# A macaron transformer layer on eight cores: second layer norm turned by DMA transposes, new host layouts, load queues, statistics and engine orders

## The chip, the cores and the metric

The kernel runs on the eight cores of one Trainium2 chip. Each core computes one sequence of 1024 tokens by itself; nothing is exchanged between them. The metric is the device time in microseconds of the slowest core, for one launch.

## The reference, cut to what matters

```python
# x: 8 sequences (one per core) of L=1024 tokens, E=256; H=16 heads of D=16; hidden size 768
def layernorm(x): return (x - mean(x)) / sqrt(var(x) + 1e-5)
def ffn(x):       # int32 weights / 127
    return (silu(x @ w_gate.T) * (x @ w_up.T)) @ w_down.T
def attention(x):
    q, k, v = split(x @ qkv_w + qkv_b, 3)
    q, k = elu(q) + 1, elu(k) + 1                 # per head
    context = einsum('hld,hlde->hle', q, cumsum(einsum('hld,hle->hlde', k, v), axis=l))
    norm    = einsum('hld,hld->hl', q, cumsum(k, axis=l))
    return (context / (norm + 1e-6)) @ out_w + out_b
x = x + 0.5 * ffn(layernorm(x))
x = x + attention(layernorm(x))
x = x + 0.5 * ffn(layernorm(x))
```

## The kernel before

The tokens are cut in two halves (h = 0, 1) of 512, each of four tiles of 128 tokens. There are six layer norms, ln+1 to ln+6: first FFN halves 0 and 1, attention halves 0 and 1, second FFN halves 0 and 1. The second of them is that of half 1 in the first FFN. Each engine runs one straight list of calls, written out by hand in a function `program`, and the lists meet only in semaphores; a call that must wait holds everything behind it on its engine.

A layer norm goes through all engines. DVE takes statistics of each tile (`ln_stats`, L726, then six small operations L732 to L741), GpSimd raises the variance to the power -0.5 (`pow_rstd`, L356), DVE applies it (`ln_apply`, L751), PE turns the rows by eight transposes in two calls, one per pair of tiles (`transpose_xn`, L1167), ACT copies the high float16 part out of PSUM (`copy_xt`, L470) and DVE subtracts it to get the low part (`lo_of_xt`, L760). Products with weights run in float16 on high and low parts. PE waits for both parts in `wait_xt` (L1151).

An FFN half has six steps n (0 to 5 and 6 to 11 in the first FFN, 12 to 23 in the second). A step has a gate product and an up product (`gate_up`, L1143, four matmuls each, into PSUM bank 0 for gate and 1 for up, the same banks for all steps), `silu_of` on ACT (L477), `gate_times_up` on DVE (L771, called h n here), `hi_of_h` on ACT (L485), `lo_of_h` on GpSimd (L381), and `down` on PE (L1223, eight matmuls). With one bank for each, the next gate product waits for silu, and the next up product for h.

The attention half has `project_qk` (four), `project_v` (two), `elu_parts`/`q_or_k`, `score` (two calls for each of four chunks, L1298, masked by DVE in `mask`, L841), `transpose_k`, `key_values` (L1317), a scan of states, `past` (L1335), `values` (L1353), `denominators` (L1371) from head sums of GpSimd (`head_sums`, L374, after `scan` on DVE, L828), `spread` (L1381), `normalise` (L882), `hi_of_o` and `lo_of_o` (L389), and `output`.

All loads are on SP's queue: x of half 0 (two DMAs), w_gate and w_up in two column parts, w_down, x of half 1, biases in three, w_qkv and w_out. ACT and DVE cast the FFN weights to float16 (L457, L941, L946). In the attention DVE also reduces the weights to their largest absolute values (`largest`, L954), from which a branch decides late whether the float16 path was exact enough; with these inputs it is, and the second run of `program` in float32 is not taken. PE begins with 17 products of zeros to raise its clock. `masks` (L914 to L929) builds small selection tiles on DVE.

## Time and profile before

| | |
|---|---|
| median of 3 runs | 148.85 us (147.81 to 149.05) |
| profiled execution | 148.04 us |
| its span on the slowest core (core 0) | 146.0 us |
| spans of the others | 143.9 to 145.0 us |
| busy: PE, weight loads, DVE | 127.8, 81.1, 106.5 us |
| busy: ACT, GpSimd | 69.0, 58.6 us |
| read from HBM, written | 4.72 MB, 1.05 MB |

The span runs from the first to the last instruction of a core. Busy time is the union of an engine's instructions; matmuls are pipelined and their ends are modelled, so a group of four shows 1.04 us when alone and 0.865 us in a stream.

### The profile page before, as it was taken

What the parts mean: (1) busy time and instruction counts of PE and PEld (TensorE: products, weight loads), DVE (VectorE), ACT (ScalarE), POOL (GpSimd) and SP (SyncE); (2) the same over time, 40 slices, a digit from 0 to 9 for tenths busy, and PEclk for the clock granted to TensorE, in tenths of its full rate; (3) what the DMA queues carried; (4) which work ended last, traced back from release to release, by engine and by line L of the source; (5) the groups of instructions that cost most, each with busy time, mean ns of one, the idle gap of its engine ahead of it and who ended that gap; (6) DMA issues with size and microseconds to landing.
All of it is one profiled execution on the core that took longest, in us unless ns stands there. A gap on an engine that the chain in (4) does not pass through costs nothing.

```text
span 146.0 us, 4564 instructions; the slowest of 8 cores (143.9 to 146.0 us)
## 1 busy us (share of the span) xinstructions
PE 127.8 (88%) x1947; PEld 81.1 (56%) x1947; DVE 106.5 (73%) x251; ACT 69.0 (47%) x123; POOL 58.6 (40%) x58
## 2 busy tenths in 40 slices
PE   6947799979979999789998979898979969999970
PEld 2334353646634487564766867695456527565660
DVE  7962698969887389996738977999986886344350
ACT  4065437633538992337479613651318314543510
POOL 8710365335657650236830690200128553063600
PEclk9999999999999999999999999999999999999998
DMA  4699880000000000000000000000000000004004
GB/s 141 157 291 250 184 257 16 4 0 0 0 0 4 2 0 0 0 4 4 7 4 4 4 0 4 4 4 4 0 4 0 4 2 0 4 0 146 0 7 150
DMA packets 5048, 6.11 MB, mean 42 GB/s; under 512 B 416, under 2 KB 4256, under 8 KB 5024
## 3 DMA queue, kind: packets, MB, share of 16 engines
q1 hardware_dynamic: 5024, 5.77, 14.2%
q8 instruction: 17, 0.28, 0.9%
q14 instruction: 7, 0.06, 0.2%
HBM read 4.72 MB, written 1.05 MB: 40 GB/s over the span
## 4 chain that ended last, share of the span: by engine, by line
PE 54%; DVE 14%; issue 11%; POOL 7%; DMA 4%; ACT 4%; SPq 1%; POOLq 0%; DVEq 0%; ACTq 0%
PE ps L1143 29%; PE ps L1223 10%; DMA wu<-w_up 4%; PE ps L1167 4%; PE ps L1298 3%; PE ps L1353 3%; PE ps L1335 3%; DVE stats L726 3%; POOL hT L374 2%; POOL oT L389 2%; DVE scores L841 2%; DVE xr L787 2%; POOL hT L381 2%; DVE h L771 1%; ACT silu L477 1%
## 5 line engine op out<-in xcount | busy, mean ns | idle before, releaser
L381 POOL TENSOR_TENSOR hT<-h,hT 128x512 f16<-128x512 f32 x22 | 26.2, 1193 | 43.3 <-ACT hT L485 43.3
L1143 PE MATMUL ps<-xT,wg 128*128 128x512 f16 (+1 forms) x100 | 24.8, 371 | 2.7 <-ACT xT L470 1.2
L771 DVE SCALAR_TENSOR_TENSOR h<-ps,silu 128x512 f32<-128x512 f32 x24 | 16.5, 688 | 14.1 <-PE ps L1143 5.8
L1143 PE MATMUL ps<-xT,wu 128*128 128x512 f16 (+1 forms) x100 | 24.9, 371 | 1.7 <-DVE h L771 1.6
L477 ACT ACTIVATE silu<-ps 128x512 f32<-128x512 f32 x24 | 14.3, 594 | 24.4 <-PE ps L1143 24.4
L1223 PE MATMUL ps<-wd,hT 128*128 128x256 f16 x192 | 23.6, 273 | 0.0
L1223 PEld LDWEIGHTS ps<-wd,hT 128*128 128x128 f16 x192 | 18.8, 98 | 5.3
L485 ACT ACTIVATE hT<-h 128x512 f16<-128x512 f32 x24 | 14.9, 625 | 14.2 <-DVE h L771 14.1
L1143 PEld LDWEIGHTS ps<-xT,wu 128*128 128x128 f16 x100 | 9.1, 98 | 12.4 <-DVE h L771 3.5
L1143 PEld LDWEIGHTS ps<-xT,wg 128*128 128x128 f16 x100 | 9.3, 98 | 11.7 <-ACT xT L470 1.5
L356 POOL TENSOR_TENSOR rstd<-var_eps,minus_half 128x4 f32<-128x4 f32 (+1 forms) x7 | 6.6, 938 | 15.4 <-DVE var_eps L741 15.4
L1298 PE MATMUL ps<-qz,hT 32*64 32x128 f32 x256 | 10.8, 280 | 1.1 <-DVE scores L841 0.6
L374 POOL TENSOR_TENSOR hT<-hT,kcum 128x512 f32<-128x512 f32 x4 | 6.8, 1709 | 12.0 <-DVE kcum L828 12.0
L1143 PE MATMUL ps<-xT,wqkv 128*128 128x512 f16 x48 | 11.0, 379 | 0.1
L841 DVE TENSOR_TENSOR scores<-ps,causal_sub 128x1024 f32<-128x1024 f32 x8 | 9.7, 1212 | 1.3 <-PE ps L1298 1.3
L1167 PE MATMUL ps<-ident,xn 128*128 128x128 f32 x48 | 7.3, 280 | 3.3 <-DVE xn L751 3.3
L1298 PEld LDWEIGHTS ps<-qz,hT 32*64 32x64 f32 x256 | 6.9, 131 | 4.2 <-issue 2.2
L760 DVE TENSOR_TENSOR xT<-ps,xT 128x512 f16<-128x512 f32 x12 | 7.6, 677 | 2.1 <-ACT xT L470 2.0
L470 ACT ACTIVATE xT<-ps 128x512 f16<-128x512 f32 x12 | 6.8, 592 | 4.9 <-PE ps L1167 4.9
L1167 PEld LDWEIGHTS ps<-ident,xn 128*128 128x128 f32 x48 | 5.2, 140 | 6.2 <-issue 5.2
L1353 PE MATMUL ps<-scores,v_tok 64*32 64x64 f32 x512 | 6.9, 224 | 1.4 <-issue 1.2
L751 DVE TENSOR_SCALAR xn<-xr,mean,rstd 128x256 f32<-128x256 f32 x16 | 7.3, 509 | 1.0 <-POOL rstd L356 1.0
(114 smaller groups left out, 194.0 us busy)
## 6 DMA issues: line engine op xcount, KB each, us to landing
xin<-x SPq DMA_DIRECT2D x4, 256.0 KB, 7.6
out<-xr SPq DMA_DIRECT2D x4, 256.0 KB, 2.5
wd<-w_down SPq DMA_DIRECT2D x1, 768.0 KB, 13.5
wqkv<-w_qkv SPq DMA_DIRECT2D x1, 768.0 KB, 10.2
wg<-w_gate SPq DMA_DIRECT2D x1, 512.0 KB, 8.7
wu<-w_up SPq DMA_DIRECT2D x1, 512.0 KB, 10.6
wg<-w_gate SPq DMA_DIRECT2D x1, 256.0 KB, 6.3
wu<-w_up SPq DMA_DIRECT2D x1, 256.0 KB, 6.5
```

Source lines behind the costliest of these rows:

```text
L374: nc.gpsimd.tensor_tensor(z[:, h, f, :], qT[:, h, f, :], kcum[:, h, f, :], ALU.mult).then_inc(z_done, 1)
L381: nc.gpsimd.tensor_tensor(hT16[:, s // KF, s % KF, 1, :], h32[:, n % 2, :], hT16[:, s // KF, s % KF, 0, :], ALU.subtract).then_inc(h_lo_do ...
L477: nc.scalar.activation(silu[:, n % 2, :], ps[:, GATE, :], ACT.Silu, scale=W_SCALE / XN_UP).then_inc(silu_done, 1)
L485: nc.scalar.activation(hT16[:, s // KF, s % KF, 0, :], h32[:, n % 2, :], ACT.Copy).then_inc(h_hi_done, 1)
L760: nc.vector.tensor_tensor(xT16[:, h, :, 1, tok], ps[:, XT_BANK[(at - 1) % N_LN] + i, :].rearrange("p (k n) -> p k n", k=KE), xT16[:, h, :, ...
L771: nc.vector.scalar_tensor_tensor(out=h32[:, n % 2, :] if split else hT[:, s // KF, s % KF, :], in0=ps[:, UP, :], scalar=W_SCALE * (H_UP if ...
L841: nc.vector.tensor_tensor(scores[:, n % 3].rearrange("p w g f v q -> p (w g f v) q"), ps[:, SC:SC + 2, :].rearrange("p w (x q) -> p (w x) ...
L1143: last = nc.tensor.matmul(dst, stationary, moving, start=(i == 0), stop=(i == len(terms) - 1))
L1167: last = nc.tensor.transpose(ps[:, XT_BANK[(at - 1) % N_LN] + i, col:col + P], xn[:, t, f * P:f * P + P], ident[:, :])
L1223: last = nc.tensor.matmul(dst, part, (wd16 if split else wd)[:, k, :], start=(k == 0 and r == 0 and t % 2 == 0), stop=(k == KF - 1), skip_ ...
L1298: last = nc.tensor.matmul(ps[a * SUB:a * SUB + SUB, SC + g % 2, col:col + P], kT[rows, n // T, f, at:at + SUB], qz[rows, n // T, f, :, at: ...
L1353: last = nc.tensor.matmul(ps[GROUP * g:GROUP * g + GROUP, NUM + a, col:col + SUB], v_padded(keys, n, 8 * f + 2 * g + v), scores[keys, n % ...
```

## The change

- **DMA transposes.** For the second layer norm alone (`BY_DMA = (2,)`) PE's eight transposes are left out. ACT writes the high part of the normed rows from SBUF to a new tile xn16, DVE the low part beside it, and SP issues one DMA transpose per tile (four), which write xT16. PE waits for their semaphores in `wait_xt`.
- **Host layouts.** The host lays x, the output and all weights out by partition, so that each partition's data is one run; the biases become one load. **Weights on ACT's queue:** the four loads of w_gate and w_up are issued by ACT ahead of its table load.
- **Statistics.** bn_aggr per tile and one TENSOR_SCALAR take the place of six small operations; they are a call of their own, `ln_var`.
- **Banks.** Steps 1, 3 and 5 use banks 6 and 7 for gate and up.
- **High parts first.** gate_up's terms run all high parts and then the low ones, can be called for one part, and the first q/k projection waits for the low part only before its low terms.
- **Smaller ones.** `score` and `past` go through row and column groups in another order, products with a state of zeros are left out, the scan reads a broadcast one in place of a tile of ones.
- **New order** of all five lists. The float32 path gets a list of its own, which is not run.

```diff
+SPARE_BANK = (1, 3, 5)
+BY_DMA = (2,)
+        xn16 = sb("xn16", [P, T, KE, 2, P], FP16)
+        def gate_bank(n): return NUM if n in SPARE_BANK else GATE
+        def up_bank(n): return NUM + 1 if n in SPARE_BANK else UP
+        def last_user(n): return n - 1 if (n in SPARE_BANK) == (n - 1 in SPARE_BANK) else n - 2
 # SP
             load_x(0)
-            load_gate_up(0)
-            load_gate_up(1)
+            sp.dma_start(wd[:, :, :].bitcast(I32), w_down).then_inc(w_down_loaded, 16)
             load_x(1)
...
+            def turn_xn(h, at, i):
+                sp.wait_ge(xn_lo_done, 2 * turns(at) + i + 1)
+                for t in (2 * i, 2 * i + 1):
+                    sp.dma_start_transpose(xT16[:, h, :, :, t * P:t * P + P].rearrange("p k s n -> p (k s) n"),
+                                           xn16[:, t].rearrange("p k s e -> p (k s e)")).then_inc(xn_turned[i], 16)
 # GpSimd
-            nc.gpsimd.memset(ones[:, :], 1.0)
 # GpSimd, attention
                 head_sums(b, 0, 0)
                 head_sums(b, 0, 1)
+                second_heads(b, 1, 0)
+                add_b_out(b, 0)
                 add_b_out(b, 1)
-                second_heads(b, 1, 0)
-                second_heads(b, 1, 1)
-                head_sums(b, 1, 0)
-                head_sums(b, 1, 1)
                 lo_of_o(split, b, 0)
...
+                second_heads(b, 1, 1)
+                head_sums(b, 1, 0)
+                head_sums(b, 1, 1)
 # ACT
+            load_gate_up(0)
+            load_gate_up(1)
...
+                if by_dma(split, at):
+                    act.wait_ge(xn_ready, 2 * (at - 1) + i + 1)
+                    nc.scalar.activation(xn16[:, 2 * i:2 * i + 2, :, 0, :],
+                                         xn[:, 2 * i:2 * i + 2, :].rearrange("p t (k e) -> p t k e", k=KE),
+                                         ACT.Copy).then_inc(xn_hi_done, 1)
+                    return
 # ACT, order before the attention
+                silu_of(b, 11)
+                load_table(ACT.Exp)
+                copy_xt(split, 0, ln + 3, 0)
+                copy_xt(split, 0, ln + 3, 1)
 # DVE
+            def ln_var(at, i=None):
+                dve.wait_ge(stats_done, count)
+                for t in range(part.start, part.stop):
+                    last = nc.vector.bn_aggr(mean_var[:, t, :], stats[:, t, :])
+                last.then_inc(moments_done, 1)
+                dve.wait_ge(moments_done, count)
+                nc.vector.tensor_scalar(var_eps[:, part], mean_var[:, part, 1], 1.0 / (XN_UP * XN_UP),
+                                        LN_EPS / (XN_UP * XN_UP), ALU.mult, ALU.add).then_inc(var_ready, 1)
 # DVE, start of its new order
+                    masks()
+                ln_stats(xin[:, 0], ln + 1, 0, x_loaded[0])
+                ln_stats(xin[:, 0], ln + 1, 1, x_loaded[0])
+                ln_var(ln + 1, 0)
+                ln_var(ln + 1, 1)
+                ln_apply(xin[:, 0], ln + 1, 0)
+                ln_apply(xin[:, 0], ln + 1, 1)
+                    float16_of_up()
+                lo_of_xt(split, 0, ln + 1, 0)
+                lo_of_xt(split, 0, ln + 1, 1)
+                    float16_of_down()
+                ln_stats(xin[:, 1], ln + 2, None, x_loaded[1])
+                ln_var(ln + 2)
+                gate_times_up(split, b, 0)
+                gate_times_up(split, b, 1)
+                ln_apply(xin[:, 1], ln + 2, 0)
+                ln_apply(xin[:, 1], ln + 2, 1)
+                lo_of_xt(split, 1, ln + 2, 0)
+                gate_times_up(split, b, 2)
+                gate_times_up(split, b, 3)
+                lo_of_xt(split, 1, ln + 2, 1)
+                gate_times_up(split, b, 4)
+                    largest(0, wg[:, :, :].bitcast(I32))
+                    lo_of_attention_weight(0)
+                gate_times_up(split, b, 5)
...
+                    largest(1, wu[:, :, :].bitcast(I32))     # after reciprocals(b, 0)
...
+                    largest(2, wd[:, :, :].bitcast(I32))     # between the two lo_of_xt of ln + 5
 # PE, start of its new order
+                gate_up(split, b, 0, 0, 0, HI)
+                gate_up(split, b, 0, 1, 0, HI)
+                gate_up(split, b, 0, 0, 0, LO)
+                gate_up(split, b, 0, 1, 0, LO)
+                gate_up(split, b, 0, 0, 1, HI)
+                gate_up(split, b, 0, 1, 1, HI)
+                gate_up(split, b, 0, 0, 1, LO)
+                gate_up(split, b, 1, 0)
+                gate_up(split, b, 2, 0)
+                gate_up(split, b, 0, 1, 1, LO)
+                gate_up(split, b, 3, 0)
+                gate_up(split, b, 1, 1)
+                gate_up(split, b, 2, 1)
+                gate_up(split, b, 4, 0)
+                gate_up(split, b, 3, 1)
+                down(split, b, 0)
                 transpose_xn(split, ln + 2, 0)
                 transpose_xn(split, ln + 2, 1)
+                gate_up(split, b, 5, 0)
+                gate_up(split, b, 4, 1)
                 gate_up(split, b, 5, 1)
+                down(split, b, 1)
                 down(split, b, 2)
                 down(split, b, 3)
                 down(split, b, 4)
+                gate_up(split, b, 6, 0, None, HI)
 # PE, score
-                    for g in (2 * i, 2 * i + 1):
+                    for g in range(4):
+                        a = (g // 2 + i) % 2
 # PE, middle of the attention
                 denominators(split, b, 0)
+                score(b, 3, 1)
                 values(b, 0, 0)
                 values(b, 0, 1)
+                project_qk(split, b, 1, 2)
+                project_qk(split, b, 1, 3)
                 values(b, 1, 0)
                 values(b, 1, 1)
-                project_qk(split, b, 1, 2)
-                project_qk(split, b, 1, 3)
-                score(b, 3, 1)
```

## Rows read from the trace of the kernel before

**Rows 1.** The page, 40 equal slices of the span: DVE, DMA engines, bandwidth.
```profile
DVE  7962698969887389996738977999986886344350
...
DMA  4699880000000000000000000000000000004004
GB/s 141 157 291 250 184 257 16 4 0 0 0 0 4 2 0 0 0 4 4 7 4 4 4 0 4 4 4 4 0 4 0 4 2 0 4 0 146 0 7 150
```

**Rows 2.** Table by stage: length, busy PE, weight loads, DVE, ACT, POOL; clock, DMA.
```profile
10.70:30.02 19.32, 16.18 (x96) 8.90 (x97) 14.27 (x36) 10.09 (x16) 6.80 (x6) 1.00 0.53 139
...
51.35:66.00 14.65, 13.11 (x282) 10.36 (x281) 14.03 (x30) 7.00 (x15) 3.88 (x4) 1.00 0.01 1
...
98.70:121.60 22.90, 20.57 (x382) 12.01 (x380) 19.43 (x37) 7.56 (x15) 8.08 (x9) 1.00 0.01 3
121.60:141.20 19.60, 19.60 (x135) 12.97 (x133) 8.52 (x13) 8.86 (x16) 6.95 (x6) 1.00 0.08 28
141.20:146.00 4.80, 0.42 (x4) 0.13 (x2) 1.29 (x2) 0.00 (x0) 0.00 (x0) 0.92 0.36 118
```

**Rows 3.** The chain that ended last: start us, us, what.
```profile
34.52 1.73 PE ps L1143 x8
36.24 0.87 PE ps L1223 x8
...
43.90 0.44 PE ps L1167 x4
...
61.12 0.67 PE ps L1298 x16
...
65.94 2.75 PE ps L1143 x12
...
74.44 2.71 issue
...
81.51 3.40 POOL hT L374 x2
...
85.69 2.78 PE ps L1143 x24
...
120.44 1.21 PE ps L1167 x8
```

**Rows 4.** Timeline of the first 30 us: start, us, engine line operation, [idle before].
```profile
3.52 1.88 POOL L349 MEMSET v_tok<- 128x2048 f32 x1
...
3.79 0.47 SPq L308 DMA_DIRECT2D wd<-w_down  x1
...
4.72 0.71 DVE L737 TENSOR_SCALAR mean<-mean 128x2 f32<-128x2 f32 x1
...
10.70 0.60 PE L1143 MATMUL ps<-xT,wg 128*128 128x256 f16 x4 [1.24 <-ACT xT L470]
...
15.27 1.04 PE L1143 MATMUL ps<-xT,wu 128*128 128x512 f16 x4 [1.38 <-DVE h L771]
...
17.29 0.96 DVE L946 CAST wd<-wd 128x1536 f16<-128x1536 int32 x1 [0.18 <-DMA wd<-w_down]
...
18.97 1.39 DVE L726 BATCH_NORM_STATS2 stats<-xin 128x6 f32<-128x256 f32 x4
...
26.68 1.35 DVE L925 TENSOR_SCALAR head_sel<-iota,head 128x32 f32<-128x32 f32 x2
...
28.69 0.11 DVE L929 MEMSET resume<- 128x64 f32 x1
...
30.02 1.02 PE L1143 MATMUL ps<-xT,wg 128*128 128x512 f16 x4 [1.08 <-issue]
```

**Rows 5.** The page, DMA issues: names, count, KB each, median us to landing.
```profile
xin<-x SPq DMA_DIRECT2D x4, 256.0 KB, 7.6
out<-xr SPq DMA_DIRECT2D x4, 256.0 KB, 2.5
```

**Rows 6.** Groups by line and form: busy us, mean ns, idle before.
```profile
L954 DVE TENSOR_REDUCE absmax<-wg 128x1 f32<-128x1536 int32 x1 | 1.7, 1741 | 0.0
```

More of the change, by code:

```diff
@@ L69, with build @@
 N_VP = 4
-def build(nc, x, w_gate, w_up, w_down, w_qkv, b_cols, b_v, w_out, b_out, out):
-    x_t = x.rearrange("(h t p) e -> h p t e", h=2, p=P)
-    out_t = out.rearrange("(h t p) e -> h p t e", h=2, p=P)
+def build(nc, x, w_gate_0, w_gate_1, w_up_0, w_up_1, w_down, w_qkv, w_out, biases, out):
+    w_gate, w_up = (w_gate_0, w_gate_1), (w_up_0, w_up_1)
     with ExitStack() as ctx:
@@ new lines, in program, with program_in_float32 @@
+                hi_of_h(split, b, 20)
+                silu_of(b, 21)
+                if split:
+                    choice.append(decision(act))
+                silu_of(b, 22)
+                hi_of_h(split, b, 21)
+                hi_of_h(split, b, 22)
+                silu_of(b, 23)
+                hi_of_h(split, b, 23)
+            def program_in_float32(split, b):
+                for w in (wg, wu, wd):
+                    nc.scalar.activation(w[:, :, :], w[:, :, :].bitcast(I32), ACT.Copy).then_inc(ffn_w_ready, 1)
+                program_again(split, b)
@@ L1139, in _, with product @@
             pairs = ((HI, HI), (HI, LO), (LO, HI))
-            def product(dst, terms):
+            def product(dst, terms, first=True, final=True):
                 for i, (stationary, moving) in enumerate(terms):
-                    last = nc.tensor.matmul(dst, stationary, moving, start=(i == 0), stop=(i == len(terms) - 1))
+                    last = nc.tensor.matmul(dst, stationary, moving, start=(first and i == 0),
+                                            stop=(final and i == len(terms) - 1))
                 return last
@@ L1149, in keep_clock, with wait_xt @@
                     nc.tensor.matmul(ps[:, bank, :], zeros16[:, 0:P], zeros16[:, :], start=True, stop=True)
-            def wait_xt(split, at, pair=1):
-                pe.wait_ge(xt_copied, 2 * (at - 1) + pair + 1)
-                if split:
-                    pe.wait_ge(xt_lo_done, 2 * (at - 1) + pair + 1)
+            def wait_xt(split, at, pair=1, part=None):
+                if by_dma(split, at):
+                    for i in range(pair + 1):
+                        pe.wait_ge(xn_turned[i], 32 * (turns(at) + 1))
+                    return
+                if part != LO:
+                    pe.wait_ge(xt_copied, xt_count(at, pair))
+                if split and part != HI:
+                    pe.wait_ge(xt_lo_done, xt_count(at, pair))
             def transpose_xn(split, at, i):
+                if by_dma(split, at):
+                    return
                 if i == 0 and at > 1:
@@ L1182, in gate_up @@
                     w = (wg16, wu16)[j]
-                    terms = [(w[:, k, cols], xT16[:, h, k, r, tok]) for k in range(KE) for r in (HI, LO)]
+                    terms = [(w[:, k, cols], xT16[:, h, k, r, tok]) for r in (HI, LO) for k in range(KE)
+                             if part in (None, r)]
                 else:
@@ L1187, in gate_up @@
                 if j == 0:
-                    if b * N_GU + n > 0:
-                        pe.wait_ge(silu_done, b * N_GU + n)
-                else:
-                    pe.wait_ge(h_done, b * N_GU + (n + 2))
-                last = product(ps[:, (GATE, UP)[j], tok], terms)
-                if pair != 0:
+                    if b * N_GU + last_user(n) >= 0:
+                        pe.wait_ge(silu_done, b * N_GU + last_user(n) + 1)
+                else:
+                    pe.wait_ge(h_done, b * N_GU + (last_user(n) + 3))
+                last = product(ps[:, (gate_bank, up_bank)[j](n), tok], terms, part != LO, not split or part != HI)
+                if pair != 0 and (part != HI or not split):
                     last.then_inc((gate_done, up_done)[j], 1)
@@ L1451, in program @@
                 project_qk(split, b, 0, 3)
[L1452 removed]
+                project_v(split, b, 0, 1)
                 down(split, b, 9)
@@ L1619 @@
     r = run_bass_kernel_spmd(nc, in_maps, core_ids=list(range(CORES)))
-    return np.stack([r.results[core]["out"] for core in range(CORES)])
+    got = np.stack([r.results[core]["out"] for core in range(CORES)])
+    return got.transpose(0, 1, 3, 2, 4).reshape(CORES, L, E)
```

866 lines of the change are left out of this document (635 added, 231 removed).

## The prediction

> **What bounds the kernel now.** I read the sliced page first [rows 1]: after the loads DVE is busy 8 or 9 tenths through the middle, and the DMA engines have nothing to do after the sixth slice. The table by stage comes next [rows 2]. Matmuls are pipelined, so a busy PE is not a working PE; I count its work by the pitch of rows in which nothing waits [rows 3]: eight matmuls of a gate or up product 1.73 us (a group of four, which is one product, 0.865), one step of down 0.87, twelve matmuls, two q/k projections, 2.75, so 1.3 each without the fill, four transposes 0.44, an output or v projection half of 2.78, sixteen score instructions 0.67, or 0.60 in a stream.
>
> By these the kernel has: 48 gate/up products 41.6, 24 down steps 20.8, 8 q/k projections 10.5, v and output 10.9, 12 transposes of normed rows 5.3, those of k and of the denominators 3.6, scores 9.6, key-values, past, values and denominators some 15. Sum 117 us. PE's part runs from the first product at 10.70 [rows 4] to about 141.2 [rows 2], 130.5 us. So 13 to 14 us in it are waits, though the busy column shows only 8. Where are they? From 10.70 to 30.02 there are 11 products, 4 down steps and 8 transposes: 13.9 us of work in 19.3, so **5.4 us of waits**; two of them are seen in the timeline, 1.38 for h of DVE and 1.08 before the first product of the second half [rows 4]. From 30.02 to 51.35 PE is full but for some 1.4 us. The last stage from 121.6 to 141.2 is full [rows 2]: its 19.9 us of work can't shrink. The other 6 to 7 us lie in the attention, where DVE is busy 14.03 of 14.65 and 19.43 of 22.90 us [rows 2], and the chain that ended last shows 2.71 us of issue at 74.44, then POOL's head sums for 3.40 before the output projection can start at 85.69 [rows 3]. The span is thus set by PE and DVE in turn, by the order in which they queue.
>
> **Part 1, the start.** SP's issues for x are unchanged; the four weight loads move to ACT's queue. Each costs the issuing engine about 0.47, as SP's issue of w_down does [rows 4], 1.9 in all ahead of ACT's table load. That engine's first copy of xT, the first thing PE needs from it, is due at 10.5, so this is covered. DVE now builds the masks before the statistics. In the old place the last of them ended at 28.80, the two head selections alone took 1.35 with POOL running [rows 4]; undisturbed I estimate 1.6 for all. A small TENSOR_SCALAR at 4.72 took 0.71 and ended with POOL's memset of v_tok [rows 4]; the same would hold the masks until that memset ends, now near 4.9, since the memset of ones (0.52) is gone. So masks end at 6.5, statistics of four tiles 1.4, variance 0.5, the power on POOL 0.8, apply 0.7, turn 0.6, copy 0.7: first product at 11.2 for 10.70. It needs the high parts alone, so DVE's subtraction (0.7) is not in this chain. Then PE waits for the low parts, which stand in DVE's queue behind the cast of w_up, until 13.0: 1.3 us.
>
> **Part 2, the first half of FFN 1.** The spare banks let gate 1, 3, 5 and up 1, 3, 5 go ahead of silu and h. With 12 products and 5 down steps, 14.7 us, and the 1.3 of waiting, product 6 could start at 27.3. Against this stands DVE's new order: the cast of w_down and the statistics of x's second half now come before h 0. In the trace w_down was there at 17.29 and the statistics ran at 18.97 [rows 4]. Up to then the queue moved about 3 MB in 14.6 us [rows 1]. Longer rows from the host layout (2 to 6 KB for 1 KB) and the earlier issue may bring both to 13 to 15; at the old rate it would be 16. h 0 is wanted at 17.7 by PE; it ends at 17.1 with loads by 14.3, at 19 with 16. I take 27.5 with a bound of 29.5, and of 26.5 below if the low parts don't wait. At equal progress the old kernel stood at 30.9 (30.02 and one down step), so the stage gives 3.4.
>
> **Part 3, the DMA transposes.** Eight PE transposes go (0.88, in the count above), ACT's copy and DVE's subtraction stay as they are, only from SBUF (0.6 and 0.68 a pair, as before). The four transposing DMAs, 128 KB each, have no row. From below: the store of 256 KB took 2.5 us to land [rows 5], so a pair of 128 KB side by side about 2.5. From above: four one behind another at 3.8 each, which is half of x's 7.6 us for 256 KB in a crowded queue [rows 5]. By my count of DVE's and ACT's queues the low part of pair 0 is ready at 20.3, of pair 1 at 22.3. I take 4 us for the second pair, nearest the store, since the queue is nearly idle from 21.9 us on [rows 1]: it lands at 26.3 and is hidden behind down 1 to 4 (3.5 us of PE). Without that cover it would cost its 4 us. From above, 15.2 us after 20.3, it is 35.5.
> The Trainium skill (VectorE: DVE Perf Modes, The three transpose paths) gives 1309 ns for 128x128 by DMA and 390 ns by TensorE; no row here shows the first, and TensorE's four take 0.44 together. Sixteen such blocks in a row would be an estimated 20.9 us; this speaks against the change and stands below as a rival.
>
> **Part 4, to the end of the first attention half.** The second FFN half is PE-bound as before; largest(0) (1.74 [rows 6]) lands ahead of h 5 and fits beside down 1 to 4. The table load of Exp now stands ahead of the copy of layer norm 3: 0.7 us of wait. The v projections are spread between q/k. From 27.5: 12 products 10.4, seven down steps 6.1, two pairs of transposes 0.9, q/k 5.2, v 2.8 and the wait of 0.7: first score at 53.6. DVE then needs residuals 1.3, statistics 1.4, variance 0.7, mask 1.2; the v bank, 1.4, no longer stands in this chain. Score (1,0) at 58.3 for 61.12 [rows 3]: 2.8. Behind it denominators, head sums and masks follow as before, but score (3,1) no longer sits behind q/k 2 and 3, and the 2.71 of issue goes; lo_of_o is ahead of the second half's head sums on POOL (3.40 [rows 3]) and add_b_out (2.6 each) is ahead of it, without a wait as it falls 5 us earlier. largest(1) 1.74 is put into it. Sum: 2.8 + 2.7 + 3.4 - 1.7 = 7.2 less; with 0.2 kept back output 0 starts at 78.7.
>
> **Part 5, second attention half and end.** DVE, between the low parts of layer norm 5 and the second normalisation, loses two of its largest (2 x 1.74), but PE's own work in this stretch (20.57 busy of 22.90 [rows 2]) then becomes the later one. I count output 1 at 105 for 111.05, that is, 1 us of the 7 is given back. Layer norm 6's statistics go ahead of h 15: 0.7, and another 0.6 off the wait for PE's h product before them: its transposes at 113.1 for 120.44 [rows 3]. From there work is 20.8 (one product pair more is left), and PE ends at 135.0; 4.8 us of residual and store follow [rows 2]. Span 139.8, and the profiled execution's time lies 2.0 above its span: 141.8. Every hand-over in the chain is followed by 0.02 to 0.3 us of issue which my count leaves out in some ten places: 1.4. **143.2 us.** The profiled run (148.04) lies 0.8 below the median shown, so I could add 0.8; I don't, as the profiled core 0 was the one with the late loads.
>
> **Costed at nothing.** bn_aggr has no row: from below 0.06 (a tiny instruction), from above 0.41 (statistics of one tile); as its input is six elements I take 0.16 with half overlapped, which makes the chain as long as the 0.7 before; from above +0.9 each in four chains, 3.6. The changed order of score and past instructions: nothing, at best 0.1 per sixteen, 1.6 in all, at worst the same lost. No-state products left out 0.2. Scan with a broadcast one: same length. The store in longer rows: 0 to 0.5.
>
> **Rivals.** (A) The forecast, chance 0.56: 140 to 146. (B) The loads keep their rate, since both queues share the same DMA engines that stand at 8 to 9 tenths [rows 1]; DVE's queue then holds h 0: +2.0, 145.2, chance 0.12. The Trainium skill (DMA: Bandwidth & Descriptors, Issuing engines are not separate DMA queues) says the same, that several issuers save only issue time. (C) The attention is DVE's: what is put in and taken out of its queue only moves waits, and half of part 4's and 5's gain fails: +3.5, 146.7, chance 0.15. For it: DVE's 14.03 of 14.65 [rows 2]; against: the 3.40 were POOL's [rows 3]. (D) The turned rows come late. Place: the first product of the second half. Free up to 27.5; even with the old kernel (5.65 us lost) when the last lands at 33.2; slower by over 1% from 34.6. At 35.5, the four at 3.8 each, it is 8.0 more, 151.2: chance 0.07. By the skill's 1309 ns a block they would land at an estimated 41. (E) They come somewhat late, 30 to 33: 146 to 148.5, chance 0.10. That the change does nothing can't be, since banks and queues differ.
>
> **How the numbers follow.** About 1% is what a measurement of this kernel can tell. Faster by over 1% (below 147.4) holds A, B, most of C and half of E: 0.83. Within 1%: 0.10. Slower: 0.07. A's own range is 140 to 146. The range given takes in B, C and most of E above, 148.0, and below the 1.4 of issue and 1.6 of the score order gained and a start at 26.5, 139.0; left out are D and the ends of E and C, under 2 in 10.
>
> **What the new profile would show.** First product near 11.2; first product of the second half at 27 to 28, with PE's wait there for the transposing DMAs under 1 us, and landings of 2.5 to 5 us. Output 0 near 79, transposes of layer norm 6 near 113, full PE after. If the wait before product 6 is over 5 us, part 3 failed; if h 0 runs after 18, part 2; if output 0 is after 82, part 4.

## The result and the profile after

The changed kernel takes **153.9 us** (median of 5, from 153.45 to 167.47), the kernel before in the same session 148.85: ratio 1.0375, 95% interval 1.0334 to 1.0415. It is slower; 143.2 was predicted, with a range of 139 to 148. The profiled execution took 153.45 us with a span of 151.5 on core 7 (150.1 to 151.5 on the eight). In the execution of 167.47 us, and in all of the last five kernels below (h1, h2, h3, i1, i2) and of before beside them, one die, that is four of the eight cores, had a lower clock and took some per cent longer; of these five the spans of the other die's cores are compared.

The page after, 40 slices of 3.79 us, and its DMA issues (for [rows 1] and [rows 5]):

```profile
PE   6931079999899999997979889998999978999990
...
DVE  7960092788669745899995999999994788426151
...
PEclk9996555999999999999999999999999999999999
DMA  4999700027000000000000000000000000003003
GB/s 132 267 250 358 241 0 0 0 50 93 0 0 0 0 4 2 0 4 4 0 4 4 6 0 4 4 4 4 4 0 4 6 0 0 0 4 138 0 6 147
...
xin<-x SPq DMA_DIRECT2D x4, 256.0 KB, 7.5
...
wd<-w_down SPq DMA_DIRECT2D x1, 768.0 KB, 8.6
wqkv<-w_qkv SPq DMA_DIRECT2D x1, 768.0 KB, 14.3
wg<-w_gate ACTq DMA_DIRECT2D x1, 512.0 KB, 11.7
wu<-w_up ACTq DMA_DIRECT2D x1, 512.0 KB, 16.0
```

PE and DVE have a hole in slices 4 and 5, where both worked before, while the DMA engines are busy to the end of it. PE's clock stands at half in slices 5 to 7, in the hole and behind it. The timeline of core 7 shows what lies in it (columns as in [rows 4]):

```profile
9.86 1.37 PE L1511 MATMUL ps<-ident,xn 128*128 128x128 f32 x8 [2.61 <-DVE xn L953]
...
12.07 0.39 PE L1479 MATMUL ps<-xT,wg 128*128 128x256 f16 x2 [0.84 <-ACT xT L573]
...
18.70 0.70 DVE L1151 CAST wu<-wu 128x1024 f16<-128x1024 int32 x1 [8.18 <-DMA wu<-w_up]
...
20.05 0.61 PE L1479 MATMUL ps<-xT,wg 128*128 128x256 f16 x2 [7.22 <-DVE xT L970]
...
26.31 0.69 DVE L981 SCALAR_TENSOR_TENSOR h<-ps,silu 128x512 f32<-128x512 f32 x1 [2.92 <-PE ps L1479]
...
31.33 5.85 SPq L363 DMA_TRANSPOSE xT<-xn  x4
...
38.58 1.02 PE L1479 MATMUL ps<-xT,wg 128*128 128x512 f16 x4 [0.57 <-issue]
...
90.90 1.36 PE L1479 MATMUL ps<-wo,oT 128*128 128x256 f16 x11
...
125.46 0.63 PE L1511 MATMUL ps<-ident,xn 128*128 128x128 f32 x4 [1.11 <-DVE xn L953]
```

DVE stands 8.18 us for w_up's second part, which lands at 18.7. Its cast is ahead of the two low parts in DVE's queue, so PE, which wants these, waits 7.22 us. By stage, core 7 (columns as in [rows 2]):

```profile
0.00:20.05 20.05, 7.97 (x30) 3.25 (x30) 9.87 (x64) 4.78 (x7) 5.83 (x12) 0.81 0.77 236
20.05:26.00 5.95, 5.95 (x21) 3.00 (x22) 3.27 (x11) 1.19 (x2) 1.01 (x1) 0.50 0.00 0
26.00:38.00 12.00, 11.75 (x73) 6.81 (x71) 9.63 (x13) 7.87 (x13) 6.15 (x5) 1.00 0.31 45
```

After the wait PE ran 5.95 us at 0.50, the level of 1.2 GHz; DVE stood 2.92 us for PE before h 0 (26.31) in that time, so it wasn't the later one. The stations, in us:

| | before | predicted | after |
|---|---|---|---|
| first product | 10.70 | 11.2 | 12.07 |
| low parts there for PE | | 13.0 | 20.05 |
| product 6 | 30.02 | 27.5 | 38.58 |
| output 0 | 85.69 | 78.7 | 90.90 |
| transposes of layer norm 6 | 120.44 | 113.1 | 125.46 |
| from product 6 to PE's end | 111.2 | 107.5 | 108.5 |

All of the 11.1 us that product 6 is late lie ahead of it. What follows it is within 1 us of the forecast. It is 2.7 us shorter than before; 0.9 of that is the down step that now stands ahead of product 6, so the gain is 1.8. The 11.1 us are, by these rows, 0.9 of later start, 5.9 of longer wait (7.22 less 1.3), some 3.0 of half clock (5.95 us at half) and some 1.3 of smaller waits, 0.57 of it before product 6.

### The profile page after: what moved, and what is told of

The parts are those of the page before. It is cut to its first block, busy times and chain, and to the rows that moved or that the text cites. A ratio compares the mean times of both kernels' runs of the same rounds, so it can differ in the third digit from the quotient of the medians.

```text
span 151.5 us, 4510 instructions; the slowest of 8 cores (150.1 to 151.5 us)
## 1 busy us (share of the span) xinstructions
PE 129.3 (85%) x1923; PEld 81.9 (54%) x1923; DVE 106.6 (70%) x239; ACT 68.5 (45%) x123; POOL 57.8 (38%) x57
## 4 chain that ended last, share of the span: by engine, by line
PE 38%; DVE 16%; issue 5%; ACT 4%; DVEq 0%; ACTq 0%
PE ps L1479 21%; PE ps L1572 8%; DVE scores L1051 3%; PE ps L1653 3%; DVE stats L929 3%; PE ps L1708 2%; PE ps L1511 2%; PE ps L1690 2%; DVE xr L997 2%; DVE xr L1101 1%; DVE kcum L1038 1%; ACT elu_r L605 1%; DVE xn L953 1%; DVE xT L970 1%; ACT elu_e L609 1%
## 5 line engine op out<-in xcount | busy, mean ns | idle before, releaser
L1479 PE MATMUL ps<-xT,wg 128*128 128x512 f16 (+1 forms) x100 | 27.5, 400 | 8.9 <-DVE xT L970 7.2
L1479 PE MATMUL ps<-xT,wu 128*128 128x512 f16 (+1 forms) x100 | 25.9, 381 | 0.1
L1572 PEld LDWEIGHTS ps<-wd,hT 128*128 128x128 f16 x192 | 18.6, 98 | 5.4 <-POOL hT L416 0.2
L588 ACT ACTIVATE hT<-h 128x512 f16<-128x512 f32 x24 | 15.0, 625 | 11.0 <-DVE h L981 10.9
L1479 PEld LDWEIGHTS ps<-xT,wu 128*128 128x128 f16 x100 | 9.9, 101 | 11.4 <-DVE h L981 1.4
L1511 PE MATMUL ps<-ident,xn 128*128 128x128 f32 x40 | 6.2, 283 | 4.0 <-DVE xn L953 3.9
L573 ACT ACTIVATE xT<-ps 128x512 f16<-128x512 f32 x10 | 5.6, 590 | 7.0 <-PE ps L1511 7.0
L409 POOL TENSOR_TENSOR hT<-hT,kcum 128x512 f32<-128x512 f32 x4 | 5.9, 1477 | 6.4 <-DVE kcum L1038 6.4
L424 POOL TENSOR_TENSOR oT<-o,oT 128x256 f16<-128x256 f32 x8 | 5.1, 673 | 7.7 <-ACT oT L679 7.7
L1018 DVE TENSOR_TENSOR hT<-elu_e,elu_r 128x512 f32<-128x512 f32 x8 | 5.5, 712 | 3.4 <-ACT elu_e L609 3.4
L1511 PEld LDWEIGHTS ps<-ident,xn 128*128 128x128 f32 x40 | 4.2, 140 | 6.7 <-issue 5.9
L970 DVE TENSOR_TENSOR xT<-ps,xT 128x512 f16<-128x512 f32 x10 | 6.4, 678 | 1.8 <-ACT xT L573 1.8
```

Of the source, the lines that this page charges most:

```text
L409: nc.gpsimd.tensor_tensor(z[:, h, f, :], qT[:, h, f, :], kcum[:, h, f, :], ALU.mult).then_inc(z_done, 1)
L588: nc.scalar.activation(hT16[:, s // KF, s % KF, 0, :], h32[:, n % 2, :], ACT.Copy).then_inc(h_hi_done, 1)
L970: nc.vector.tensor_tensor(xT16[:, h, :, 1, tok], ps[:, XT_BANK[(at - 1) % N_LN] + i, :].rearrange("p (k n) -> p k n", k=KE), xT16[:, h, :, ...
L1479: last = nc.tensor.matmul(dst, stationary, moving, start=(first and i == 0), stop=(final and i == len(terms) - 1))
L1511: last = nc.tensor.transpose(ps[:, XT_BANK[(at - 1) % N_LN] + i, col:col + P], xn[:, t, f * P:f * P + P], ident[:, :])
L1572: last = nc.tensor.matmul(dst, part, (wd16 if split else wd)[:, k, :], start=(k == 0 and r == 0 and t % 2 == 0), stop=(k == KF - 1), skip_ ...
```

## The experiments

Ratios are to the kernel before on the same chip.

### The queue of the weight loads, and the place of the cast

**e1**: SP issues the four loads again, between x's first half and w_down.

```diff
+            load_x(0); load_gate_up(0); load_gate_up(1)   # on sp
-            load_gate_up(0); load_gate_up(1)              # on act
```

> The changed kernel with one thing undone: the four loads of w_gate and w_up go back to SP's queue, between x of half 0 and w_down, in their new layouts. Theory L (the second part of w_up shares the DMA engines with all that SP's queue holds, and comes last): it lands near 12, DVE's cast runs at 12 to 13 in place of 18.70, PE's wait for the low parts falls from 7.22 to under 2 us, the granted clock stays at 1.00, first product of the second half at 27 to 29 in place of 38.58, time 142 to 145 us. Theory O (the new order of DVE, with masks and a cast ahead of what PE needs, is at fault whatever queue loads): the low parts still come after 17, time over 150 us. Theory T (the DMA transposes disturb the loads or come late): the wait stays, over 150 us.

Measured 146.5 us (146.0 to 147.3), ratio 0.990 (0.984 to 0.997). Theory L holds in the landing and in the wait, 1.87 us, but not in what it gives: the clock fell on four of the eight cores all the same, product 6 came at 29.1 to 31.3, and the time lies above the 142 to 145 expected. **f2** also puts the cast back behind the low parts; **e5** does only that and leaves the loads on ACT's queue.

```diff
-                if split:
-                    float16_of_up()
                 lo_of_xt(split, 0, ln + 1, 0)
                 lo_of_xt(split, 0, ln + 1, 1)
+                if split:
+                    float16_of_up()
```

> The kernel after with its four weight loads back on SP's queue (as in the run that took 146.5 us), and besides that DVE's cast of w_up's second part put behind the two subtractions that make the low parts, as in the kernel before. Theory: in that run DVE waited 1.79 us for w_up and PE 1.87 us for the low parts behind it; the low parts now come at 11.9, PE runs on from 11.2, product 6 starts 1.9 us sooner (29.4 for 31.3), and the time falls to 144.6. If the lower clock after that wait came from the wait, it goes too, product 6 starts at 27.5 to 28.5, and the time is 143 to 144. Rival: the clock falls because of PE's idle time before its first transposes, and DVE's queue holds h 0 anyway: product 6 not before 30.5, 145.7 to 146.5 us.

> The kernel after (weights on ACT's queue) with DVE's cast of w_up's second part behind the two subtractions that make the low parts. Theory: the order of the cast alone does not save it, because PE's product up 0 needs w_up's second part for its last half anyway: PE runs from 12.0 to about 15, waits 3 to 5 us for the cast that ends at 19.4, product 6 at 35.5 to 36.5, 150.5 to 151.5 us (after 153.9). Rival: the cast's place was the whole of it, and product 6 comes at 31 to 32, 147 us.

f2 took 145.4 (144.4 to 145.8), ratio 0.977 (0.969 to 0.985); e5 150.3 (150.0 to 151.2), ratio 1.010 (1.001 to 1.019). e5 did what the theory said, to 0.2 us. f2 fell between: the wait for the low parts went, but h 0 in DVE's queue kept product 6 at 29.2 to 30.3, near the rival's 30.5. In us, with the ratio:

| | cast ahead of the low parts | behind them |
|---|---|---|
| ACT's queue | 153.9, 1.038 (after) | 150.3, 1.010 (e5) |
| SP's queue | 146.5, 0.990 (e1) | 145.4, 0.977 (f2) |

They were measured on different chips, so the ratios count: the queue costs 4.8 or 3.3% (7.1 or 5.0 us), the cast's place 2.7 or 1.3% (4.1 or 2.0 us). That each makes the other dearer, by 1.4%, is no more than the intervals of the four ratios allow by chance; the rows below speak for it. Timelines of e1 (core 7, then core 4), f2 and e5 (slowest cores):

```profile
12.30 0.69 DVE L1150 CAST wu<-wu 128x1024 f16<-128x1024 int32 x1 [1.79 <-DMA wu<-w_up]
...
13.65 0.61 PE L1478 MATMUL ps<-xT,wg 128*128 128x256 f16 x2 [1.87 <-DVE xT L969]
...
15.33 3.66 PE L1478 MATMUL ps<-xT,wg 128*128 128x256 f16 x10
...
31.30 1.02 PE L1478 MATMUL ps<-xT,wg 128*128 128x512 f16 x4 [0.28 <-issue]
```

```profile
13.69 0.39 PE L1478 MATMUL ps<-xT,wg 128*128 128x256 f16 x2 [1.91 <-DVE xT L969]
...
14.57 2.19 PE L1478 MATMUL ps<-xT,wg 128*128 128x256 f16 x10
```

```profile
15.92 0.96 DVE L1155 CAST wd<-wd 128x1536 f16<-128x1536 int32 x1 [1.89 <-DMA wd<-w_down]
...
19.57 1.02 PE L1478 MATMUL ps<-xT,wu 128*128 128x512 f16 x4 [2.66 <-DVE h L980]
...
30.32 1.02 PE L1478 MATMUL ps<-xT,wg 128*128 128x512 f16 x4
```

```profile
19.99 0.69 DVE L1151 CAST wu<-wu 128x1024 f16<-128x1024 int32 x1 [5.42 <-DMA wu<-w_up]
...
24.24 1.86 PE L1479 MATMUL ps<-xT,wu 128*128 128x512 f16 x4 [4.10 <-DVE h L981]
```

In e1 the load lands 6.4 us sooner than after. On core 7 the clock stood at half from 11.6 to 18.5 (ten matmuls in 3.66 us); on core 4, behind a wait as long, it was full (2.19 us). In e5 the wait has moved to h 0.

**e3** is the kernel before with only the loads moved to ACT's queue.

> The kernel before with one part of the change alone: the four loads of w_gate and w_up are issued by ACT, old layouts and old orders. Theory L: the second part of w_up lands near 18 to 19 in place of 13.9, h 0 waits behind its cast, so the time rises by 4 to 8 us, to 152 to 157 us. Theory O and theory T: the queue matters little, 147.5 to 150 us.

150.65 us (150.2 to 151.7), ratio 1.017 (1.009 to 1.025): 2.4 us slower by the same load, which is less than theory L had, because it landed at 15.0 to 15.9 over the eight cores and not at 18 to 19. Why, the next section tells.

```profile
15.76 0.69 DVE L942 CAST wu<-wu 128x1024 f16<-128x1024 int32 x1 [3.43 <-DMA wu<-w_up]
...
17.11 1.89 PE L1144 MATMUL ps<-xT,wu 128*128 128x512 f16 x4 [2.36 <-DVE h L772]
```

### Why the load lands late

**e2** is the kernel after, where SP holds the biases, w_qkv and w_out back until w_up's second part has landed; **h3** holds w_down and x's second half as well.

```diff
             load_x(0)
+            sp.wait_ge(gate_up_loaded[1][1], 16)   # h3; e2: behind load_x(1)
             sp.dma_start(wd...)
```

> The changed kernel, weights still on ACT's queue, but SP waits for the second part of w_up before it issues the biases, w_qkv and w_out (1.3 MB). Theory L in its narrow form (it is these later loads that take the bandwidth): 3.3 MB instead of 4.7 stand ahead, w_up's second part lands at 12.5 to 14.5, time 144 to 148 us; as w_qkv then comes about 5 us after, it must not be late for its split at 35. If ACT's queue gets less than its share for another reason, w_up still lands after 16 and the time is over 150 us.

> The kernel after (weights on ACT's queue) in which SP issues only x's first half and then waits until w_up's second part has landed before it issues w_down, x's second half and the rest. Theory: with two queues a load of ACT's lands when everything that both queues have in flight has been moved; with 4.7 MB in flight w_up's second part landed at 18.7, with 3.4 MB (the later loads held) at 15.1, so with 2.1 MB it lands at 11.5 to 12.5, as it does on SP's queue (12.3). Rival: ACT's queue is slow by itself, and it lands at 14 to 15 us whatever else is in flight. The time says nothing here: w_down and x's second half come about 10 us late, 156 to 162 us.

e2 took 150.3 us (149.6 to 150.5), ratio 1.013 (1.006 to 1.020): the landing lies between its theory's and its rival's, the time is the rival's. h3 took 152.3 for 156 to 162 expected; its time says little, its landing is as expected. DVE's cast in e2 and in h3:

```profile
15.12 0.69 DVE L1152 CAST wu<-wu 128x1024 f16<-128x1024 int32 x1 [4.61 <-DMA wu<-w_up]
```

```profile
11.76 0.69 DVE L1152 CAST wu<-wu 128x1024 f16<-128x1024 int32 x1 [0.29 <-DMA wu<-w_up]
```

Over the eight cores the cast starts at 18.5 to 19.4 with all 4,610 KB in flight (after), at 15.1 to 15.7 with 3,328 KB (e2) and at 10.6 to 12.0 with 2,048 KB (h3). That is 2.7 and 3.0 us for each 1,000 KB (medians of the cores). So ACT's queue isn't slow by itself: in these three its last load arrives about when everything that both queues have issued has been moved. In one queue the same load has 1,536 KB ahead of it and lands at 11.1 to 12.5 (e1), whatever is issued behind it. The Trainium skill (DMA: Bandwidth & Descriptors, Queues, rings and completion order) says that each DMA engine goes round-robin over the queues that have work, packet by packet. The packets of the trace agree. Each is one row: 6,144 bytes for w_down and w_qkv in SP's queue, 1,024 and 2,048 for w_gate and w_up in ACT's. From 6 to 9 us (after, core 7), with w_down in flight, SP's queue moved 646 KB and ACT's 160; from 11 to 13, with x's rows of 2,048 bytes, 361 and 376.

So the host layout of the same change has a part in the late landing: its longer rows give SP's queue more for each turn. In e3, with the old rows of 1,024 bytes (3,072 for w_qkv), w_up's second part landed at 15.0 to 15.9, while SP's loads went on to 22 us. SP also issued its last loads later there, and no run separates the two.

**f6** is the kernel before with the host layouts alone.

> The kernel before with the host layouts alone (x, the FFN weights, w_qkv, w_out and the output in the order in which SBUF holds them; biases as before). Theory: rows of 2 to 6 KB move faster, x's first half lands about 0.3 us sooner and w_down by 1 to 2 us; the kernel before waits for w_down and x's second half only in DVE, so product 6 starts 0.5 to 1.5 us sooner: 147 to 148 us, 0.5 to 1% faster. Rival: the transfers are bound by the DMA engines' rate and not by their rows: landings and time as before, 148.3.

148.2 us, ratio 0.996 (0.991 to 1.000), product 6 at 28.7 on the slowest core for 30.0: some 0.4% faster. That is a little under what the theory had, hardly to be told from nothing, and the rival's 148.3 fits as well.

### The clock, and matmuls that do nothing

The clock of the kernel after doesn't fall behind the long wait: on all eight cores it is at half before 13 us, after PE has stood idle for 2.2 to 2.8 us ahead of its first transposes (9.86 above). The kernel before stands 0.8 us or less there, and its clock is full on all cores. Two edits go with this idle time: DVE's masks, now ahead of the statistics, and the loads on ACT's queue (in e3, with the old order, PE stood 1.5 to 3.7 us there, and five cores were at half before 15 us).

**e4** is the kernel after with 32 products of zeros in the long wait.

> The changed kernel with 32 products of zeros (128x512, to a free bank) in PE's list behind the first two high-part products, where it waits 7.22 us. They fill the wait (32 x 0.216 = 6.9 us) and compute nothing. If the half clock after the wait costs what its rows say (10 matmuls of 512 and 256 columns at twice their time, and what follows until 26.0), the clock stays at 1.00 and the time falls by 2 to 3 us, to 151 to 152 us; if the cold clock lay in the shade of DVE, which is late anyway, the time stays at 153 to 154.5 us.

157.8 us (156.9 to 158.6), ratio 1.063 (1.055 to 1.070): slower still by 4 us, which neither theory had. **f4** is f2 with 25 instead of 17 products of zeros ahead of PE's first transposes.

> As the run with SP's queue and the cast behind the low parts, with 25 instead of 17 products of zeros ahead of PE's first transposes, to cover the 2.7 us that PE stands idle there. Theory that this idle time lets the clock fall: granted clock full from 10 to 20 us, product 6 2 us sooner than without the added products, 142.5 to 144 us. Rival: the clock has nothing to do with it, or DVE is the later one up to product 6: the same time as without, within 0.5 us. Second rival: more instructions on PE give pauses later in its queue, as the run with 32 products of zeros in the wait showed: 8 more would give 1 us more.

146.6 us (146.5 to 147.5), ratio 0.988 (0.982 to 0.995): 1.3 slower than f2, though product 6 starts at 30.22 for 30.32. Timelines of f4 and e4, slowest cores:

```profile
9.86 1.37 PE L1510 MATMUL ps<-ident,xn 128*128 128x128 f32 x8 [0.42 <-DVE xn L952]
...
79.80 0.30 PE L1707 MATMUL ps<-scores,v_tok 64*32 64x64 f32 x4 [0.50 <-issue]
...
90.94 0.37 PE L1652 MATMUL ps<-qz,hT 32*64 32x128 f32 x2 [0.56 <-issue]
...
97.93 1.02 PE L1478 MATMUL ps<-xT,wg 128*128 128x512 f16 x4 [0.48 <-issue]
...
108.24 1.02 PE L1478 MATMUL ps<-xT,wg 128*128 128x512 f16 x4 [1.26 <-issue]
```

```profile
13.55 9.53 PE L1486 MATMUL ps<-zeros 128*128 128x512 f16 x32
...
22.93 0.38 PE L1479 MATMUL ps<-xT,wg 128*128 128x256 f16 x2
...
38.29 1.02 PE L1479 MATMUL ps<-xT,wg 128*128 128x512 f16 x4 [0.28 <-issue]
...
98.03 0.60 PE L1726 MATMUL ps<-hT,head_sel 128*32 128x128 f32 x10 [0.85 <-issue]
...
106.61 0.30 PE L1708 MATMUL ps<-scores,v_tok 64*32 64x64 f32 x4 [1.06 <-issue]
...
117.46 0.47 PE L1708 MATMUL ps<-scores,v_tok 64*32 64x64 f32 x15 [2.07 <-issue]
```

f4's first theory held in its clock and not in its gain: on all eight cores the clock was full from 10 to 19 us, but product 6 came at 28.8 to 30.2 for 29.2 to 30.3 in f2, where DVE stands for w_down anyway. f2's clock was at half for some 3 us between 9 and 15 on seven cores; its slowest core is the one where it wasn't.

Over all kernels with the weights on SP's queue and the masks first (e1, f1, f2, g1, h1) PE stood 1.7 to 3.4 us ahead of the transposes, and 25 of 40 cores fell to half there. With the masks in their old place (g3, h2, i1, i2) it stood 2.0 or less, and none of 32 did before 18 us. What decides between cores with the same idle time isn't shown. The price is read within e1: the three cores with some 7 us at half start product 6 at 30.7 to 31.3, the other five at 29.1 to 30.0, so about 1.5 us.

e4 doesn't price the half clock of the kernel after. Its clock was at half before its zeros began, so these took 9.53 us for the 6.9 planned and held PE until 22.93, some 1.9 us after the low parts were there (the cast at 19.67, and 1.35 from it to the products as after). Behind them the clock was full, and product 6 came 18.6 us after the cast for 19.9 after (medians of the eight cores 18.3 and 18.9). But from 87 us on PE pauses for nothing that the profile names, 5.2 us in five places.

### What the transposing DMAs bring

**f1** is e1 with layer norm 2 turned on PE (`BY_DMA = ()`), **g2** is f1 with `WARM = 9`, so that PE has as many matmuls as in e1.

> The kernel after with its four weight loads back on SP's queue, and layer norm 2 turned on PE again: no transposing DMA at all. Theory of the prediction: the eight PE transposes cost 0.9 us and come back onto PE, whose wait for the turned rows was only 0.28 us in the run with SP's queue; 0.6 to 0.9 us slower than that run, 147.1 to 147.4. Rival: the transposing DMAs hold the first product of the second half back by more than they save, since DVE and ACT make the halves earlier than PE's queue asks for them: the run without them is faster, 145 to 146.

> The run without transposing DMAs (149.0 us, 1931 matmuls), with 9 instead of 17 products of zeros ahead of the first transposes, so that PE has as many matmuls (1923) as with the transposing DMAs. Theory: of the 2.5 us that the eight PE transposes cost there, 0.9 are their own time and 1.5 the pauses of issue in the attention that come with eight more matmuls ahead of it; with 1923 these pauses go from 1.7 to 0.3 us and the time is 147.2 to 147.7. Rival: the pauses belong to the transposes or to chance: 148.7 to 149.3. Fewer zeros may let the clock fall sooner, which the granted clock before 16 us would show.

f1: 149.0 us, ratio 1.004 (1.000 to 1.007), 1.4% or 2.0 us above e1 where 0.9 was expected. g2: 147.8 (147.2 to 148.6), ratio 0.996 (0.992 to 1.000), 0.8% or 1.2 us less than f1 by leaving out eight products of zeros, though its product 6 is later (32.9 for 32.3): PE stood 4.6 us ahead of its transposes, and the clock was at half from 8 us on, on five cores. The pauses of issue past 50 us, slowest cores:

| matmuls on PE | pauses, us |
|---|---|
| 1923 (after, e1, f2, g1, g2, g3) | 0.2 to 0.7, one |
| 1931 (f1, f4) | 1.7 and 2.8, four each |
| 1955 (e4) | 5.2, five |

So of the 2.0 us some 1.2 go with the eight matmuls' number. The rest, 0.8 us (g2 less e1, 0.6% with about as much again of noise), is near the 0.88 booked for the transposes, and not clear of nothing. The number isn't all there is to it: the kernel before has 1947 matmuls and pauses of 0.5 to 1.8 us on its cores, in one to four places.

### The rest up to the forecast

In f2, h 0 stands behind w_down and the statistics, as part 2 feared: 2.66 us. **g1** puts h 0 ahead of the cast of w_down, **g3** also the masks back to their old place.

> As the run of 145.4 us with SP's queue and the cast of w_up behind the low parts; besides that h 0 goes ahead of the cast of w_down in DVE's queue (h 1 stays behind the statistics). Theory: in that run PE waited 2.66 us for h 0, which stood behind the landing of w_down (15.9) and the statistics; now h 0 ends at 15.5, PE's wait is gone, product 6 starts at 27.7 to 28.7 instead of 30.3, and the time is 143.0 to 144.0 us, the prediction's. Rival: the wait only moves, to h 1 or to the high and low parts of the turned rows, since DVE waits for w_down all the same: product 6 at 29.5 to 30.3, 144.6 to 145.4.

> As g1 (SP's queue, cast behind the low parts, h 0 ahead of the cast of w_down), with DVE's masks back in their old place behind h 4. Theory: they hold the start by what they take, 0.8 us (first product 11.17 there, 10.3 with the old order and the host layouts); PE is then sooner by up to 0.8, and DVE later by 2.3 us near 25, where PE waits for the low parts of the turned rows only if it is the later: 142.3 to 143.5 us, or 0.5 less than g1. Rival: behind h 4 they hold the second low part and so the turned rows by 2 us, product 6 is no sooner than in g1, and the time is the same or 0.5 more.

146.7 (ratio 0.989, 0.985 to 0.993) and 147.0 us (0.988, 0.977 to 0.998): neither is below f2, and g1 is slower than its rival too. Timeline of g1, slowest core:

```profile
16.48 0.69 DVE L980 SCALAR_TENSOR_TENSOR h<-ps,silu 128x512 f32<-128x512 f32 x1 [3.16 <-PE ps L1478]
...
24.07 6.64 SPq L370 DMA_TRANSPOSE xT<-xn  x4
...
32.08 1.02 PE L1478 MATMUL ps<-xT,wg 128*128 128x512 f16 x4 [1.35 <-issue]
```

The wait went over to the turned rows. Now DVE normalises later, SP issues the transposes from 24.07 to 30.71, and PE waits 1.35 us for the last. Part of it is the clock: DVE stood 3.16 us for PE before h 0, and PE's clock was at half from 11 to 14 us. The five cores with half clock start product 6 at 31.2 to 32.1, the three without at 30.1 to 30.5. In g3 the masks' old place gave nothing. **h1** therefore loads x's second half ahead of w_down and puts the cast of w_down behind h 1; **h2** also moves the masks.

```diff
-                if split:
-                    float16_of_down()
                 ln_stats(xin[:, 1], ln + 2, None, x_loaded[1])
                 ln_var(ln + 2)
                 gate_times_up(split, b, 0)
                 gate_times_up(split, b, 1)
+                if split:
+                    float16_of_down()
```

> As the run of 145.4 us (SP's queue, cast of w_up behind the low parts), with x's second half ahead of w_down in SP's queue and, in DVE's, the cast of w_down behind h 0 and h 1 instead of ahead of the statistics. Theory: in that run h 0 ended at 19.4 because DVE stood until 15.9 for w_down; x's second half (512 KB for 768 KB) is there by 14.5 to 15, h 0 ends at about 17.3, the normed rows are made 1.8 us sooner too, so that the transposing DMAs are issued sooner than in the run with h 0 first (24.1), and product 6 starts at 28.5 instead of 30.3: 143.4 to 144.2 us. Rival: the transposing DMAs or w_down's cast before down 0 take the wait over: product 6 at 29.8 to 30.5, 145 to 146 us.

> As h1, with DVE's masks back in their old place behind h 4: the start is 1.3 us sooner (first product 9.5 to 9.9 as in g3), and PE's gain lasts only if x's second half, which sets h 0, is not the later one. Theory: h 0 is bound by the landing of x's second half (15), so the earlier start gives less than 0.5 us and the masks 2.3 us later in DVE's queue cost up to that: the same as h1 within 0.5 us. Rival: everything before product 6 moves by 1.3 us and the time is 1 us below h1.

Span of the slowest core of the other die, median of the executions: h1 143.2, h2 142.2, before 145.1 us. In h1 product 6 starts at 29.2 to 30.4, so its rival held; the place of the masks is worth 1 us, against its theory, with product 6 at 27.0 to 28.6. In h1 three of these four cores have half clock between 9 and 15 us, in h2 none. **i2** repeats h2, **i1** puts DVE's second low part of the turned rows ahead of h 3.

> The kernel of h2 again (SP's queue, cast of w_up behind the low parts, x's second half ahead of w_down in both queues, masks behind h 4), on another chip: there all runs had one die at a lower clock, its other die's cores had spans of 141.2 to 141.9 us and product 6 started at 28.3 to 28.6. Theory: with an undisturbed span of 142 and 2 us around it the time is 143.5 to 144.3 us, 3.2 to 3.8% below before. Rival: a core with a later landing sets the time, 145 to 145.5 us as for the run with the cast alone.

> As h2, with DVE's second low part of the turned rows ahead of h 3. In h2 PE waited 1.29 to 1.40 us before product 6 for the last transposing DMA, whose issue ended at 26.9 and began behind that low part, ready at 23.2; ahead of h 3 it is ready at 22.0. Theory: the last two transposing DMAs and product 6 come 0.9 to 1.2 us sooner (27.5 us), and the time is 0.7 to 1.1 below the other run of this call. Rival: SP's issues, 1.3 to 1.7 us each, follow one another without a gap anyway, or h 3 takes the wait over: the same time within 0.3 us.

i2 142.5 (142 expected) and i1 142.4, before 146.0 us (the times of all eight cores: 146.3, 146.4 and 150.0). Product 6 in i2, then in i1 (core 6 of the same chip), each with PE's next wait for h:

```profile
28.37 1.02 PE L1478 MATMUL ps<-xT,wg 128*128 128x512 f16 x4 [1.15 <-issue]
...
31.77 1.04 PE L1478 MATMUL ps<-xT,wu 128*128 128x512 f16 x4 [0.65 <-DVE h L980]
```

```profile
28.54 1.02 PE L1478 MATMUL ps<-xT,wg 128*128 128x512 f16 x4 [0.85 <-issue]
...
32.25 1.04 PE L1478 MATMUL ps<-xT,wu 128*128 128x512 f16 x4 [0.96 <-DVE h L980]
```

i1 shortens the wait for the transposing DMAs and gives it to h: its rival held. The shortest time measured is f2's 145.4, 2.3% below before. h2 and i2 lie 2.0 and 2.4% below before by their spans, so that they beat f2 isn't shown.

## Why the prediction was wrong

**The step that failed** is in parts 1 and 2: "Then PE waits for the low parts, which stand in DVE's queue behind the cast of w_up, until 13.0", and the landings taken for the loads. I asked when w_down and x's second half would land, and these did come early: w_down at 10.3 (issued at 1.67, 8.6 to landing), x's last part by 13.3, where I had 13 to 15. But I left w_up's second part at its old landing. It went to a queue that shares the engines with all that SP issues, and SP, rid of four issues, had issued 3 MB by 5.6 us, in rows of up to 6 KB for the 1 and 2 of ACT's. What w_down gained w_up lost: 18.7 for some 12. And the edit that moved its cast ahead of the low parts made it the one load that everything waits for. The term was 1.3 us of wait and measured 7.22. The half clock, which I had put at nothing, took 5.95 us for some 3.0 us of work; it goes with the 2.61 us that PE now stands idle before its first transposes. The late start of 0.9 (first product at 12.07) is the same cause as the wait: the first part of w_up lands at 10.9, and ACT casts it ahead of its copy of xT. With the loads on SP's queue the first product is at 11.17 (e1, f2).

**Rival B** named the mechanism (both queues on the same engines) and priced it at 2.0 us because it looked at h 0 behind w_down; the load that pays was another. That was the mis-sized term: 7.1 us by the ratios of after and e1.

**Part 2's bound** was missed by 0.8 us once the queue was undone: with loads at 16 I had product 6 at 29.5, and f2 has 30.3 with w_down at 15.9. The value taken, 27.5, was reached only by some cores of h2, i1 and i2, with x's second half loaded first. The count of the old kernel's waits was off by one product: ahead of 30.02 there are 12 and not 11, so the waits were 4.5 us and not 5.4; the sum doesn't use it.

**Part 3** held in the main: landings of 2.5 to 4.1 us (4.8 at most over the cores) and the wait before product 6 at 0.57 on the slowest core, 0.5 to 1.5 over the eight for the 1 us named; rivals D and E did not occur. But the turned rows aren't hidden with room to spare. From SP's first issue to the last landing it took 7.2 us (31.33 to 38.48), where I had 6.0, as SP is held 1.2 to 2.0 us by each issue, and product 6 starts 0.1 us after that landing, in f2, g1, h2 and i1 too. The gain was booked as 0.88 and is 0.8 by the ratios, with 1.2 more from the shorter stream. That the cover can go is shown by g1. The estimate from the Trainium skill's 1309 ns for a block (VectorE: DVE Perf Modes, The three transpose paths), 41 us for the last landing, is not what the runs show: four DMAs of four blocks each were issued in 5.85 us and landed in 4.1 at most.

**Parts 4 and 5** held as lengths: from product 6 to output 0 they gave 51.2, and it was 52.3; to PE's end 107.5 and 108.5. The masks were held by POOL's memset as expected; bn_aggr took 0.12 a tile for two and 0.1 for four, near the 0.16 taken. Rival C did not occur.

With the loads on SP's queue and the cast behind the low parts the kernel took 145.4, inside the range; the sign hung on one landing. Even so the gain was 2.3% and not the 3.8% forecast.

## What to carry to other kernels

Before moving loads to a second queue, list every load by who waits for it first and recompute its landing as if all bytes issued by then, on both queues, had to be moved before the last of the smaller queue, above all when the other queue's rows are longer (with short rows it came 3 us sooner, in e3); a second queue takes away the order that one queue gave. Don't put a cast that waits for a late load ahead of work that the matmul engine needs. Look at what the clock does when work moves ahead of the matmul engine's first products. When a wait is removed, ask what stands next at the same hand-over: here w_up, then h 0 behind w_down, then the transposing DMAs, then a later h.

## What was not expected of the hardware

Eight more matmuls at the start cost 1.2 to 1.3 us (f4 against f2, f1 against g2), in pauses of 0.2 to 1.3 us that lie 70 to 100 us later, in or behind runs of small matmuls; with 32 more there were 5.2 us of pauses. The Trainium skill (Runtime: NRT & Kernel Launch, Instruction fetch mechanics) says that an engine's instructions arrive in blocks of 16 KiB by its own DMA queue and that crossing into the next is mostly hidden. f4's page has such a queue (packets, MB, share of the engines' time):

```profile
q8 instruction: 17, 0.28, 0.8%
```

That is 16 KB a packet. On f4's core 1 four of them end at 78.3, 89.6, 96.9 and 106.8 us, and PE's four pauses at 79.8, 90.9, 97.9 and 108.2. Over all kernels and cores 270 of 277 such pauses past 50 us end 0.9 to 1.7 us after the end of a packet of this queue; of PE's other rows one in eight starts so. So the traces here say that crossing isn't always hidden. The times speak for waits for a block; no run changed the blocks to try it.

The clock depends on more than the last wait. In e1 a wait of 1.87 us lies inside some 7 us at half clock on core 7, and waits of 1.43 to 2.06 us on cores 4 to 6 have full clock before and behind them. In f2 a wait of 2.66 us (core 0) changed nothing either.
